# Starting the three-pair bank rotation two row tiles earlier, with the calls of all engines reordered

**Trace summary.** How to read it: one execution, slowest core, us unless ns; L and a number is a source line. 1 busy time by engine, 2 the same in 40 slices (tenths; PEclk the granted TensorE clock), 3 DMA queues, 4 the chain that set the end, 5 groups by cost and what they waited for, 6 DMA issues and landing times.

```text
span 82.0 us, 1810 instructions; the slowest of 8 cores (81.2 to 82.0 us)
## 1 busy us (share of the span) xinstructions
PE 75.2 (92%) x525; PEld 49.9 (61%) x525; DVE 66.9 (82%) x317; ACT 57.9 (71%) x139; POOL 43.3 (53%) x103
## 2 busy tenths in 40 slices
PE   4999999999999999999999999999998999999800
PEld 3666887449657966598467759896442344444700
DVE  4848699996864579699997997999999999999900
ACT  1809654799979977997989997107959998597000
POOL 5058251647004805259050141890797899999960
PEclk9999999999999999999999999999999999999999
DMA  0202871000000000000000000000000200000324
GB/s 22 40 15 66 216 209 35 0 0 0 0 0 0 0 0 4 12 0 0 0 0 0 12 0 0 0 0 0 0 0 31 97 0 12 0 0 0 128 90 166
DMA packets 3493, 2.37 MB, mean 29 GB/s; under 512 B 494, under 2 KB 3100, under 8 KB 3484
## 3 DMA queue, kind: packets, MB, share of 16 engines
q1 hardware_dynamic: 3450, 2.25, 9.0%
q10 hardware_dynamic: 34, 0.01, 0.2%
HBM read 1.21 MB, written 1.05 MB: 28 GB/s over the span
## 4 chain that ended last, share of the span: by engine, by line
PE 60%; DVE 25%; DMA 4%; issue 4%; POOLq 2%; POOL 1%; ACTq 1%; ACT 1%
PE ps_o L576 18%; DVE acc L1310 14%; PE ps_s L559 10%; PE ps_y L653 6%; DMA y<-in_x_dram 4%; PE ps_s L537 4%; PE ps_a L546 2%; PE ps_a L521 2%; PE ps_y L475 2%; PE ps_o L485 2%; PE ps_y L398 2%; DVE acc L1297 2%; PE ps_b L593 2%; POOLq L63 1%; DVE h2T_lo L1207 1%
## 5 line engine op out<-in xcount | busy, mean ns | idle before, releaser
L576 PEld LDWEIGHTS ps_o<-u,probs 128*128 128x128 f32 x128 | 15.0, 192 | 0.9 <-ACT probs L873 0.5
L576 PE MATMUL ps_o<-u,probs 128*128 128x129 f32 x128 | 15.4, 276 | 0.0
L900 ACT ACTIVATE y_odd<-ps_y,combine_y 128x128 f32<-128x128 f32 x36 | 10.4, 386 | 4.3 <-PE ps_y L653 4.3
L1310 DVE SCALAR_TENSOR_TENSOR acc<-ps_y,combine_y,acc 128x128 f32<-128x128 f32 x36 | 12.4, 344 | 0.9 <-PE ps_y L653 0.5
L1687 POOL TENSOR_TENSOR half_sums<-y_odd 128x512 f32<-128x512 f32 x7 | 8.9, 1269 | 2.5 <-ACT y_odd L900 2.5
L873 ACT ACTIVATE probs<-th 128x1024 f32<-128x1024 f32 x8 | 8.4, 1054 | 0.2
L863 ACT ACTIVATE th<-ps_s,unscale 128x512 f32<-128x512 f32 x12 | 7.8, 686 | 0.0
L1310 DVE SCALAR_TENSOR_TENSOR acc<-ps_s,combine_y,acc 128x128 f32<-128x128 f32 x20 | 6.9, 345 | 0.1
L653 PE MATMUL ps_y<-expert_hi,h2T_hi 128*128 128x512 f16 x18 | 6.8, 379 | 0.1
L653 PE MATMUL ps_y<-expert_lo,h2T_hi 128*128 128x512 f16 x18 | 6.8, 379 | 0.0
L653 PE MATMUL ps_y<-expert_hi,h2T_lo 128*128 128x512 f16 x18 | 6.8, 379 | 0.0
(11 more groups left out here) (273 smaller groups left out, 197.6 us busy)
## 6 DMA issues: line engine op xcount, KB each, us to landing
out_dram<-out_sb SPq DMA_DIRECT2D x3, 256.0 KB, 2.1
expert_w<-in_L_ffn_expert_w_dram SPq DMA_DIRECT2D x1, 512.0 KB, 6.1
beta_w<-in_L_ffn_beta_w_dram SPq DMA_DIRECT2D x1, 512.0 KB, 7.2
out_dram<-out_sb SPq DMA_DIRECT2D x2, 128.0 KB, 1.9
attn_w<-n_attention_weights_dram SPq DMA_DIRECT2D x1, 64.0 KB, 3.2
emb<-in_L_tok_emb_weight_dram SPq DMA_DIRECT2D x1, 56.0 KB
conv<-n_L_tok_conv_weight_dram ACTq DMA_DIRECT2D x1, 1.0 KB
emb<-in_L_tok_emb_weight_dram SPq DMA_DIRECT2D x1, 6.5 KB
```

What stands on the lines that cost most here:

```text
L576: last = nc.tensor.matmul(o, probs[b % 2][:, t, s * P:(s + 1) * P], u1[b][:, t, 0:D + 1], start=(t == 0), stop=(t == J - 1))
L900: last = nc.scalar.activation(y_odd[i // 2 % 4][:, i % 2, n, :], y, ACT.Copy, scale=combine_y[b][:, j, HE + n:HE + n + 1])
L1310: nc.vector.scalar_tensor_tensor(acc[b][:, j, :], y_slot(b, j)[0][0][:, e * D:(e + 1) * D], combine_y[b][:, j, e:e + 1], acc[b][:, j, :], ...
```

**Starting point.**

| | before |
|---|---|
| time, median of 3 runs | 83.83 us (83.78 to 83.93) |
| the profiled execution's own time, and its span | 84.02 us, 82.0 us |
| spans of the 8 cores | 81.2 to 82.0 us |
| mean granted TensorE clock of the cores | 0.986 to 1.000 |
| TensorE matmul busy | 75.2 us, 92% of the span |
| VectorE busy | 66.9 us, 82% |
| ScalarE busy | 57.9 us, 71% |
| GpSimd busy | 43.3 us, 53% |
| chain that ended last | TensorE 60%, VectorE 25%, DMA 4% |

**Reference program.**

```python
h = relu(conv(fake_quant(emb)[y], fake_quant(conv_weight)))      # 512 x 128 a sequence
u = layernorm(h)
scores = tanh((u @ W) @ u.T)
h = h + softmax(scores) @ u
x = layernorm(h)
logits = x @ gate_w + router_gamma
rw, sel = top_k(softmax(logits), 2)
combine = sum(one_hot(sel, 8) * rw[..., None], axis=1)
eo = einsum('nl,eld->end', x, expert_w) + expert_b[:, None, :]   # all 8 experts
mod = gam[:, None, None] * eo + bet[:, None, :]
out = h + einsum('ne,end->nd', combine, mod)
```

**Modification.** The rotation over three pairs begins at row tile 6, which is (1, 2), instead of at row tile 8, which is (2, 0). Row tiles 6 and 7 keep the pairs `ps_y` and `ps_s`; 8 takes `ps_o` instead of `ps_y`, 9 `ps_y` instead of `ps_s`, 10 `ps_s` instead of `ps_o`, 11 `ps_o` instead of `ps_y`, 12 `ps_y` instead of `ps_s`, and 13 to 15 are shifted likewise. The lists of calls of TensorE, ScalarE, VectorE and GpSimd are reordered; no call is added or dropped.

```diff
-        THIRD_FROM = 8
+        THIRD_FROM = 6
...
 # TensorE, start
             embed(0)
+            spread_rows(3)
             spread_attn_max()
-            spread_rows(3)
             embed(1)
             keep_warm(ps_b, 2)
+            instruction_means()
             embed(2)
             embed(3)
-            instruction_means()
+            centre_experts(0)
+            mean_products()
             turn_u1(0)
-            centre_experts(0)
+            bias_products()
             project_first()
-            mean_products()
-            spread_weight_max()
+            centre_experts(1)
+            turn_u1(1)
+            spread_bias_max()
             scores_first(0)
             scores_first(1)
-            turn_u1(1)
-            bias_products()
+            spread_weight_max()
             project(1)
...
 # TensorE, experts
             experts(1, 2, 0)
             experts(1, 2, 1)
+            experts(1, 3, 0)
             experts(1, 3, 1)
-            experts(1, 3, 0)
             experts(2, 0, 1)
             experts(2, 1, 1)
             turn_combine(2)
+            experts(2, 0, 0)
+            bias_rows(2)
+            experts(2, 1, 0)
             experts(2, 2, 1)
-            bias_rows(2)
-            experts(2, 0, 0)
-            experts(2, 1, 0)
...
 # VectorE, start
             measure_gate()
+            measure_attn()
             quant_emb()
-            make_h_scale()
             quantize_emb()
             make_table()
+            make_h_scale()
             one_hot(2)
-            measure_attn()
+            one_hot(3)
             stats_1(0)
             aggregate_1(0)
-            one_hot(3)
             stats_1(1)
...
 # VectorE, from the last attention on
             stats_2(3)
+            add_expert(1, 0, 0)
             aggregate_2(3)
-            add_expert(1, 0, 0)
+            add_expert(1, 0, 1)
             h2_lo(2)
             h2_lo(3)
             routing(2, 1)
-            add_expert(1, 0, 1)
...
```

More of the change, by code:

```diff
@@ L688, in _ @@
             scores_first(3)
-            spread_bias_max()
             centre_gate()
             scores(1, 0)
+            scores(1, 1)
             turn_u1(2)
-            scores(1, 1)
             attend(0, 0)
@@ L698, in _ @@
             project(2)
-            centre_experts(1)
             turn_h2(0, 0)
@@ L703, in _ @@
             scores(1, 3)
+            scores(2, 0)
             turn_u1(3)
             gate(0)
-            scores(2, 0)
             scores(2, 1)
@@ L712, in _ @@
             project(3)
+            scores(2, 2)
             turn_combine(0)
-            scores(2, 2)
             scores(2, 3)
@@ L723, in _ @@
             experts(0, 1, 0)
+            scores(3, 2)
             gate(1)
+            scores(3, 3)
             attend(2, 0)
+            experts(0, 2, 0)
             attend(2, 1)
[L727 to L730, removed]
             attend(2, 2)
             attend(2, 3)
-            attend(3, 0)
+            experts(0, 1, 1)
             turn_combine(1)
             experts(0, 3, 0)
+            bias_rows(1)
+            attend(3, 0)
             attend(3, 1)
             attend(3, 2)
-            bias_rows(1)
             attend(3, 3)
@@ L742, in _ @@
             turn_h2(2, 1)
+            experts(1, 0, 0)
             turn_h2(3, 0)
             turn_h2(3, 1)
-            experts(1, 0, 0)
             experts(0, 3, 1)
@@ L758, in _ @@
             turn_combine(2)
+            experts(2, 0, 0)
+            bias_rows(2)
+            experts(2, 1, 0)
             experts(2, 2, 1)
-            bias_rows(2)
-            experts(2, 0, 0)
-            experts(2, 1, 0)
             experts(2, 3, 1)
             experts(3, 0, 1)
+            turn_combine(3)
             experts(2, 2, 0)
+            bias_rows(3)
             experts(2, 3, 0)
-            turn_combine(3)
+            experts(3, 0, 0)
             experts(3, 1, 1)
             experts(3, 2, 1)
-            bias_rows(3)
-            experts(3, 0, 0)
             experts(3, 1, 0)
@@ L909, in _ @@
             relu(1)
+            means_copy()
             relu(2)
-            means_copy()
+            relu(3)
             u1_out_first()
-            relu(3)
+            norm_1(1)
             attn_out()
             p_out_first()
-            norm_1(1)
+            norm_1(2)
+            u1_hi(1)
             tanh(0, 0)
             tanh(0, 1)
-            u1_hi(1)
-            norm_1(2)
             exp(0, 0)
@@ L925, in _ @@
             exp(0, 1)
-            norm_1(3)
+            tanh(1, 0)
             u1_hi(2)
-            tanh(1, 0)
             tanh(1, 1)
             exp(1, 0)
+            norm_1(3)
             p_hi(2)
@@ L935, in _ @@
             exp(1, 1)
+            u1_hi(3)
             gate_exp(0)
-            u1_hi(3)
             experts_hi(0)
@@ L941, in _ @@
             tanh(2, 1)
+            p_hi(3)
             combine_out(0)
-            p_hi(3)
+            exp(2, 0)
             tanh(2, 2)
             tanh(2, 3)
-            exp(2, 0)
             h2_hi(1)
+            tanh(3, 0)
+            tanh(3, 1)
             exp(2, 1)
-            tanh(3, 0)
+            exp(3, 0)
+            gate_exp(1)
             y_out(0, 0)
-            gate_exp(1)
-            tanh(3, 1)
-            exp(3, 0)
             tanh(3, 2)
@@ L956, in _ @@
             exp(3, 1)
+            combine_out(1)
             y_out(0, 1)
-            combine_out(1)
             y_out(0, 2)
@@ L963, in _ @@
             gate_exp(2)
+            gate_exp(3)
             y_out(1, 0)
             y_out(1, 1)
-            gate_exp(3)
             y_out(1, 2)
             y_out(1, 3)
+            combine_out(2)
             y_out(2, 0)
-            combine_out(2)
             y_out(2, 1)
             y_out(2, 2)
+            combine_out(3)
             y_out(2, 3)
-            combine_out(3)
             y_out(3, 0)
@@ L1341, in _ @@
             measure_gate()
+            measure_attn()
             quant_emb()
-            make_h_scale()
             quantize_emb()
             make_table()
+            make_h_scale()
             one_hot(2)
-            measure_attn()
+            one_hot(3)
             stats_1(0)
             aggregate_1(0)
-            one_hot(3)
             stats_1(1)
+            aggregate_1(1)
             norm_1_on_vector(0)
-            aggregate_1(1)
+            stats_1(2)
+            shift_1(1)
+            take_means()
+            aggregate_1(2)
             scale_attn()
+            stats_1(3)
+            shift_1(2)
+            measure_bias()
+            split_attn()
             measure_experts()
[L1356 to L1361, removed]
             aggregate_1(3)
-            shift_1(2)
             u1_lo(1)
             make_scales()
-            measure_bias()
-            scale_gam()
+            shift_1(3)
             p_lo(1)
-            shift_1(3)
             split_gate()
             scale_bias()
+            scale_gam()
+            u1_lo(2)
             invert_sums(0, 0)
             residual(0, 0)
-            u1_lo(2)
             invert_sums(0, 1)
@@ L1386, in _ @@
             routing(0, 6)
+            routing(0, 7)
             softmax_sum(0)
-            routing(0, 7)
             routing(0, 8)
@@ L1393, in _ @@
             routing(0, 11)
+            u1_lo(3)
             routing(0, 12)
-            u1_lo(3)
+            invert_sums(1, 0)
             routing(0, 13)
@@ L1398, in _ @@
             combine_weights(0, 2)
+            residual(1, 0)
+            invert_sums(1, 1)
             combine_weights(0, 3)
-            invert_sums(1, 0)
             combine_weights(0, 4)
-            residual(1, 0)
             combine_weights(0, 5)
-            invert_sums(1, 1)
             residual(1, 1)
             stats_2(1)
+            start_acc(0)
             p_lo(3)
-            start_acc(0)
-            aggregate_2(1)
             add_expert(0, 0, 0)
@@ L1413, in _ @@
             add_expert(0, 0, 3)
+            aggregate_2(1)
             h2_lo(1)
             add_expert(0, 1, 0)
+            add_expert(0, 1, 1)
+            add_expert(0, 1, 2)
             routing(1, 1)
             routing(1, 2)
-            add_expert(0, 1, 1)
             routing(1, 3)
+            add_expert(0, 1, 3)
             routing(1, 4)
-            add_expert(0, 1, 2)
             routing(1, 5)
             routing(1, 6)
-            add_expert(0, 1, 3)
             routing(1, 7)
             routing(1, 8)
+            softmax_sum(1)
+            softmax_inv(1)
             routing(1, 9)
             routing(1, 10)
-            softmax_sum(1)
+            add_expert(0, 2, 0)
             routing(1, 11)
-            softmax_inv(1)
-            invert_sums(2, 0)
+            add_expert(0, 2, 1)
             routing(1, 12)
-            residual(2, 0)
             routing(1, 13)
-            add_expert(0, 2, 0)
+            add_expert(0, 2, 2)
             combine_weights(1, 1)
             combine_weights(1, 2)
```

(85 more changed lines are left out.)

**Estimate beforehand.** TensorE was taken to bound the kernel up to about 57 us, VectorE from there on. Gains of 0.3 us and 0.1 us summed to 0.4 us off 83.83 us: 83.45 us, 82.9 to 84.1 us in 8 of 10 cases.

**After the run.** The edit hardly moved the run time (-0.22%).

The changed kernel takes 83.58 us (median of 15 runs, 83.47 to 83.78), the kernel before beside it 83.82 us. The ratio is 0.9978, with a 95% interval of 0.9970 to 0.9986: 0.18 us faster (0.12 to 0.25), about half of the 0.38 us forecast. It was timed a second time, with three of the experiments, at a ratio of 0.9975 (0.9963 to 0.9988). In a few executions a die ran at a lower granted clock and the kernel took about 93 us: the ratios leave these out, the medians do not.

What follows compares the result with a forecast made beforehand.

Steps and rivals of the forecast that it cites:

- The start: Start of the kernel: last one-hot ahead of the first statistics, attention-weight maximum into earlier idle time; 0.3 us off TensorE's chain.
- the 0.3 us carried to 57 us: TensorE bounds the kernel up to about 57 us, so 0.3 us come off its chain.
- the later statistics cost nothing: First sequence's statistics slip some 0.5 us, but the transposes needing them slip too, behind other matmuls: no cost.
- The way to the other side: Before the first scores: about 3 us more TensorE work delays tanh, attention waits 0.8 us for exp, 84.3 us; slower 0.22.
- What sets the end: From 57 us on: VectorE bounds the kernel; short dependent steps better interleaved gain 0.1 us.
- The refills: Expert stage: the refill at 64.97 us, 0.44 us after its preceding matmul, finds a free bank and its gap goes.
- The wait of 0.21 us that was to stay: Expert stage, 62.79 us: gap concerning row tiles 5 and 7, whose pairs stay, so it remains.

**Why the prediction was half right.**

**The start: sized about right, but not what arrived.** The forecast was 0.3 us off TensorE's chain, by the fourth one-hot ahead of the first statistics. It measured 0.40 us between the first and the fourth embedding, with the maximum of the attention weight moved ahead as well. A second gain was not priced: `make_h_scale`, two short operations, no longer stands between the reciprocal and the table of embeddings. On average over the cores the table starts 0.94 us behind the reading of the maximum of the embedding instead of 1.10 us, and the first embedding 1.53 us instead of 1.67 us. The forecast listed the moved calls of VectorE and took this one for free, since it follows at once. But VectorE runs its calls in order, and the kernel lets it wait for the semaphore of each operation of this chain. In the trace with the call ahead of the table, its first operation starts 0.20 us behind the reciprocal although it does not read its result, the second 0.19 us behind the first, and the next call, which waits for neither, 0.07 us behind the second, though that has a record of 0.16 us. The Trainium skill ("Perfetto Trace Analysis", Optimizing Scalar/DVE Operations) gives the per-instruction overheads of VectorE and ScalarE as engine-busy times and says that the profiled latency is about twice as long. The trace agrees in kind, with 0.07 us against a record of 0.16 us.

**The step that failed: the 0.3 us carried to 57 us with nothing lost on the way.** The forecast held that the later statistics cost nothing, since the transposes that need them come later too, and it gave the other moved calls up to 57 us no cost in its sum. The statistics did start 0.5 us later (2.15 us behind the first embedding instead of 1.66 us) and no transpose waited for them. It was the other calls that cost. Mean over the cores, from the first embedding to GpSimd's first operation on the last statistics, the changed kernel takes 49.97 us and the one before 49.47 us: instead of 0.3 us won, 0.5 us lost. Of the 0.40 us at the fourth embedding 0.23 us are left at the first attention, at equal work. Then the transposes of the first attended sequence wait 0.26 us for VectorE's residual, and the next scores 0.29 us until ScalarE's tanh has read their bank, because the second centring of expert weights on TensorE (`centre_experts(1)`, 0.86 us), which stood ahead of those transposes and gave the other engines time, has moved to the start; 0.50 us are lost up to the last projection. Behind the last attention a further 0.30 us are lost, since VectorE now does one weighted sum, 0.26 us, ahead of the last aggregation, on which GpSimd waits.

The way to the other side that the forecast named came about in its first half alone: the first tanh starts 12.90 us behind the first embedding instead of 9.95 us, 2.95 us later, as reckoned, but attention never waited for exp. TensorE waited at other places, for VectorE's residual and for a bank that tanh had still to read. The forecast also took the centring for a mere delay. Put back behind the projection of the third sequence alone, it made the kernel 0.5 us slower (ratio 1.0039 against 0.9978): at the start, in the new order, it covers a wait of 0.69 us for ScalarE behind the first projection. With the scores that wait for tanh moved back behind the transposes and the gate alone, the kernel was 0.3 us slower (83.98 against 83.65 us). So the 0.50 us are located by the trace, but neither call put back wins them again.

**What sets the end: wrong engine.** The forecast had VectorE bounding everything from 57 us on, because it is busy 4.9 us of 5, and gave it 0.1 us. GpSimd does. It shows 4.05 to 4.69 us busy of 5, but its steps depend on each other, with about 0.15 us between the two adds of a sum. The trace of the kernel before shows it already: on average over the cores VectorE ended at 77.68 us and GpSimd at 78.86 us. Its core 7, the last operations of VectorE and GpSimd:

```profile
77.78 0.28 DVE L1317 TENSOR_TENSOR out_sb<-ps_a,acc 128x128 f32<-128x128 f32 x1
...
77.83 1.40 POOL L1703 TENSOR_TENSOR out_sb<-acc,odd_sum 128x256 f32<-128x256 f32 x2
```

Timeline of the changed kernel, core 5: GpSimd's wait for the last statistics and its last sums, then VectorE's last operation and the store.

```profile
57.46 0.20 POOL L1644 TENSOR_TENSOR var<-mv,eps 128x4 f32<-128x4 f32 x1 [0.92 <-DVE mv L1202]
...
75.17 1.28 POOL L1687 TENSOR_TENSOR half_sums<-y_odd 128x512 f32<-128x512 f32 x1
76.61 0.72 POOL L1693 TENSOR_TENSOR odd_sum<-half_sums 128x256 f32<-128x256 f32 x1 [0.17 <-POOL half_sums L1687]
77.30 1.40 POOL L1703 TENSOR_TENSOR out_sb<-acc,odd_sum 128x256 f32<-128x256 f32 x2
...
77.39 0.28 DVE L1317 TENSOR_TENSOR out_sb<-ps_a,acc 128x128 f32<-128x128 f32 x1
...
78.72 0.82 SPq L378 DMA_DIRECT2D out_dram<-out_sb  x2
```

GpSimd ends at 78.70 us and the store starts at 78.72 us; VectorE has been done for a microsecond. Two runs show it. With the rotation begun at row tile 8 again, VectorE ended 1.00 us later and first embedding to end grew by only 0.13 us. With one sum moved from GpSimd to VectorE the kernel went from 83.65 us to 83.34 us, although VectorE had more to do. In that stage the change wins 0.52 us: GpSimd no longer waits for ScalarE's share of the tiles (0, 2) and (0, 3), 1.60 us instead of 1.90 us, and the rest takes 19.64 us instead of 19.86 us. The second part fits the new order, in which `finish_on_pool(0, 2, 2)` no longer follows directly on the sum that it needs; that was not run by itself.

**The refills: right for the one that was priced.** The refill of a bank in the expert stage that came 0.44 us after the matmul before it comes 0.22 us after it, and it counts little. The wait of 0.21 us that was to stay went too, since two calls changed places, and another refill now waits 0.32 us for VectorE.

**The cause of the measured 0.2 us.** Losses of 0.80 us and gains of 0.82 us behind the first embedding cancel: first embedding to end is 74.00 us before, 73.95 and 73.99 us in two traces of the changed kernel. What arrives is the earlier table: VectorE makes it before `make_h_scale` and no longer behind it. From VectorE's reading of the maximum of the embedding to the end the cores take on average 75.67 us before and 75.48 and 75.51 us in the changed kernel, 0.16 to 0.19 us less, and 0.14 to 0.15 us of that lie ahead of the first embedding. With this one call moved in the kernel before, the same stretch is 75.49 us. With `make_h_scale` put back ahead of the table alone, the ratio to the kernel before is 0.9997 (0.9979 to 1.0014) instead of 0.9978 (0.9970 to 0.9986), and with four such operations added ahead of it the kernel takes 84.23 us instead of 83.65 us, 0.58 us for an embedding 0.67 us later. The earlier bank rotation is not the cause: with it undone alone the kernel took 83.71 us beside 83.97 us for the one before, ratio 0.9957 (0.9923 to 0.9990). What stays open is the exact share of the one call: with it put back the stretch from the maximum to the end grew by only 0.06 to 0.09 us in one trace, the intervals of the two ratios just overlap, and the call moved alone in the kernel before measured 0.9990 (0.9965 to 1.0014), which settles nothing by itself.

**What to carry to other kernels.**

Before crediting a gap closed early on, name for each later stage the engine that has to deliver at the moment when the leading one arrives: a gain of 0.4 us at the start was gone 20 us later, because the other engines had not become earlier. Work moved from one hole to another is worth the difference of the two holes, and a new order can open a hole of its own: 0.69 us at the start against 0.26 us in the middle here, so that putting the work back was no repair. Which engine sets the end is read from its last operation against the start of the last store, not from busy shares: an engine of dependent steps is full at 4.7 us of 5.

**What the runs showed that was not expected.**

- VectorE could end a full microsecond later (78.53 against 77.53 us) at 0.13 us on the end, although it was busy 4.86 us of 5 and the chain of waits of the kernel before runs through it: where two engines are nearly level, the inferred chain may follow the one that doesn't set the end. In the changed kernel it steps from VectorE at 77.29 us to GpSimd's last add at 77.30 us, though by the order of the calls the sums of VectorE that this add reads were done by 75.31 us.
- A GpSimd add of 1.27 us took 1.45 us on all eight cores when a VectorE add with both inputs in SBUF, itself 0.90 us, ran into its first 0.3 us.
- The inputs' landing alone moves the start of the first embedding: the mean over the cores of VectorE's reading of the maximum lay between 5.77 and 6.06 us in ten traces. Stretches have to be measured from an event behind the loads, or a luckier landing is taken for a gain.
